# Hand-placed table loads, a mean copy between squares, residual additions on one engine, and operand order in the gate scores

### Which function is being tuned?

```python
yc = (yc - mu) * rsqrt(var + 1e-5) * ln_weight + ln_bias   # over the 192 channels
x = x + gelu(yc)                                           # scan's output plus residual
t = to_tokens(x)
t = t + attention(_ln_t(t))                                # _ln_t: (v - mean) / sqrt(var + eps), over channels
xn = _ln_t(t)
scores = einsum('bsd,de->bse', xn, gate_w) + gate_b        # softmax, best 2 of 4 experts
h = gelu(einsum('bsd,edh->ebsh', xn, w1) + b1)
y = einsum('ebsh,ehd->ebsd', h, w2) + b2                   # summed with the gates, added to t
```

### Which lines change?

The scalar engine's table set with logarithm and exponential is loaded by hand at the start of each norm phase and again after the GELUs. The copy of the second mean stands between the squares of the first and of the second image. The GELUs come before the weights' split. All residual additions are DVE's; POOL had the first two images. In the expert phase the first hidden tile goes operand by operand over both column halves, each with a wait of its own, and the gate scores go through the four 32-row groups before the second operand tile.

```diff
-            w_in, gelu_done, added_first, added_second, stored = (sem(n) for n in (
-                "w_in", "gelu_done", "added_first", "added_second", "stored"))
+            w_in, gelu_done, added, stored = (sem(n) for n in ("w_in", "gelu_done", "added", "stored"))
...
             def means(s):
                 if s >= SETS:
-                    pe.wait_ge(*added((s - SETS + 1) * IMG - 1))
+                    pe.wait_ge(added, (s - SETS + 1) * CS)
...
+            nc.scalar.preload_act_table_set("natural_log_exp_and_others")
             act.wait_ge(ready, 2)
             copy_mean(0)
-            squares(0)
+            squares(0, [0])
             copy_mean(1)
+            squares(0, [1])
...
             invert(1)
+            if x1 is not None:
+                gelu(0)
+                gelu(1)
+                nc.scalar.preload_act_table_set("natural_log_exp_and_others")
             for n in range(len(splits)):
                 split(n)
             if x1 is not None:
-                gelu(0)
-                gelu(1)
                 copy_mean(2)
...
         def _(pool):
-            if x1 is not None:
-                for b in range(IMG):
-                    pool.wait_ge(x_in[b], 2 * DMA)
-                    for i in range(2):
-                        pool.wait_ge(gelu_done, 2 * b + i + 1)
-                        v = xr[i][:, b * L:(b + 1) * L]
-                        nc.gpsimd.tensor_tensor(v, image(i, b), v, ALU.add).then_inc(added_first, 1)
...
             def residual():
-                for b in range(IMG, B):
+                for b in range(B):
                     dve.wait_ge(x_in[b], 2 * DMA)
                     for i in range(2):
                         dve.wait_ge(gelu_done, 2 * b + i + 1)
                         v = xr[i][:, b * L:(b + 1) * L]
-                        nc.vector.tensor_tensor(v, image(i, b), v, ALU.add).then_inc(added_second, 1)
+                        nc.vector.tensor_tensor(v, image(i, b), v, ALU.add).then_inc(added, 1)
...
             def scores():
                 pe.wait_ge(gw_in, 4 * DMA)
-                for c in range(CH):
-                    s, g = divmod(c, CS)
+                for s in range(CH // CS):
                     for i in range(2):
-                        last = nc.tensor.matmul(psc[32 * g:32 * g + 32, s * HALF:(s + 1) * HALF], gw[i][:],
-                                                xy[i][:, c * HALF:(c + 1) * HALF], start=(i == 0), stop=(i == 1))
+                        for g in range(CS):
+                            c = s * CS + g
+                            last = nc.tensor.matmul(psc[32 * g:32 * g + 32, s * HALF:(s + 1) * HALF], gw[i][:],
+                                                    xy[i][:, c * HALF:(c + 1) * HALF], start=(i == 0), stop=(i == 1))
...
+            def first_hidden(b):
+                for i, (w, x) in enumerate(PARTS):
+                    if i == 0:
+                        pe.wait_ge(x_high, 2 * b + 1)
+                    elif i == 2:
+                        pe.wait_ge(x_low, b + 1)
+                    elif i == 4:
+                        pe.wait_ge(xB_low, b + 1)
+                    for half in range(2):
+                        last = nc.tensor.matmul(ph[:, half * HALF:(half + 1) * HALF], w[:, 0, 0:128].bitcast(F32R),
+                                                x[:, bass.ds(b * L + half * HALF, HALF)].bitcast(F32R),
+                                                start=(i == 0), stop=(i == len(PARTS) - 1))
+                last.then_inc(h_full, 1)
...
             def body(b, first):
-                pe.wait_ge(x_low, b + 1)
-                pe.wait_ge(xB_low, b + 1)
+                if not first:
+                    pe.wait_ge(x_low, b + 1)
+                    pe.wait_ge(xB_low, b + 1)
                 for n in range(NE):
-                    hidden(b, n)
+                    if first and n == 0:
+                        first_hidden(b)
+                    else:
+                        hidden(b, n)
```

More of the change, by code:

```diff
@@ L796, in wide_used @@
             return (cen_done, r * B + m + 1) if m < B else (norm_done, r * B + m - B + 1)
-        def added(b):
-            return (added_first, 2 * (b + 1)) if b < IMG else (added_second, 2 * (b + 1 - IMG))
         @block.sync
@@ L812, in _ @@
                 for b in range(B):
-                    sp.wait_ge(*added(b))
+                    sp.wait_ge(added, 2 * (b + 1))
                     for i, (c0, n) in enumerate(CT):
```

### Where does the old version spend its time?

The page is one execution under the profiler, slowest core; times in us unless marked ns, Lnnn a source line. Parts: engine busy times, 40 slices in busy tenths (PEclk is TensorE's granted clock), DMA queues, the critical chain, the costliest instruction groups (busy, mean ns, idle before and its releaser), DMA issues. The chain is left out here.

```text
span 2599.6 us, 26844 instructions
## 1 busy us (share of the span) xinstructions
PE 2274.9 (88%) x9522; PEld 992.9 (38%) x9522; DVE 1680.8 (65%) x1272; ACT 1065.6 (41%) x1195; POOL 1298.1 (50%) x550
## 2 busy tenths in 40 slices
PE   7988899877899788997767489999984999999998
PEld 3432243322433223332221045455430455555554
DVE  4789999999999999999997544554543311111111
ACT  2445454454554455554443544454433221112111
POOL 0689999899998999989994210000002100000000
PEclk9988999999999999999998589999995999999999
DMA  3211111221111211112212142322403011010100
GB/s 88 51 39 41 33 41 35 57 57 33 41 35 45 65 37 41 33 41 57 50 33 62 49 96 49 89 65 57 102 20 101 24 40 49 25 49 24 45 27 12
DMA packets 43315, 126.06 MB, mean 48 GB/s; under 512 B 11241, under 2 KB 12201, under 8 KB 42793
## 3 DMA queue, kind: packets, MB, share of 16 engines
q1 hardware_dynamic: 43176, 124.32, 19.3%
HBM read 32.99 MB, written 9.50 MB: 16 GB/s over the span
## 5 line engine op out<-in xcount | busy, mean ns | idle before, releaser
L704 POOL TENSOR_TENSOR hc<-hst,bc 128x1024 f32<-128x1024 f32 x384 | 909.1, 2388 | 114.1 <-DVE hst L641 111.0
L641 DVE TENSOR_TENSOR_SCAN hst<-pda,dbu 128x1024 f32<-128x1024 f32 x384 | 874.3, 2277 | 7.6 <-DVE dbu L632 6.6
L495 ACT ACTIVATE pda<-pda,a_neg 128x1024 f32<-128x1024 f32 x384 | 416.2, 1086 | 434.2 <-PE pda L328 431.0
L632 DVE TENSOR_TENSOR dbu<-pdtu,bc 128x1024 f32<-128x1024 f32 x384 | 460.9, 1200 | 57.1 <-PE pdtu L315 56.6
L328 PE MATMUL pda<-pdt,sel 128*128 128x512 f32 x768 | 293.3, 464 | 112.9 <-DVE hst L641 112.2
L315 PE MATMUL pdtu<-pdu,sel 128*128 128x512 f32 x768 | 314.1, 491 | 59.8 <-DVE dbu L632 57.8
L356 PE MATMUL py<-hc,ssum 128*32 128x256 f32 x3072 | 348.8, 526 | 15.0 <-POOL hc L704 14.4
L1742 DVE SCALAR_TENSOR_TENSOR termA<-pA,b,gA 128x1024 f32<-128x1024 f32 x16 | 20.5, 1284 | 462.7 <-PE pB L1607 451.6
L1649 ACT ACTIVATE hid<-ph,b 128x1024 f32<-128x1024 f32 x96 | 107.0, 1114 | 452.8 <-PE ph L1591 452.8
L328 PEld LDWEIGHTS pda<-pdt,sel 128*128 128x128 f32 x768 | 120.8, 198 | 371.4 <-DVE hst L641 268.6
L302 PE MATMUL pz<-xy,wbc 128*128 (+1 forms) x480 | 222.9, 551 | 6.4 <-issue 1.6
(11 more groups left out here) (217 smaller groups left out, 2506.6 us busy)
## 6 DMA issues: line engine op xcount, KB each, us to landing
pdt<-tH SPq DMA_DIRECT2D x48, 256.0 KB, 3.6
pdt<-tL SPq DMA_DIRECT2D x48, 256.0 KB, 4.3
pdu<-spW SPq DMA_DIRECT2D x48, 256.0 KB, 4.3
pdu<-spL SPq DMA_DIRECT2D x48, 256.0 KB, 3.9
stack<-hi SPq DMA_DIRECT2D x64, 128.0 KB, 2.4
stack<-lo SPq DMA_DIRECT2D x64, 128.0 KB, 2.4
gA<-gates_scratch SPq DMA_DIRECT2D x16, 512.0 KB, 4.2
udup<-xy SPq DMA_DIRECT2D x24, 256.0 KB, 4.6
```

The source lines that it names most:

```text
L495: nc.scalar.activation(pda[u % 2][:], pda[u % 2][:], ACT.Exp, scale=a_neg[:, g:g + 1]).then_inc(decay_done, 1)
L632: nc.vector.tensor_tensor(dbu[u % 3][:], pdtu[:], bc[:, k, 0, :], ALU.mult).then_inc(dbu_done, 1)
L641: nc.vector.tensor_tensor_scan(o(hst[u % NH_ST]), o(pda[u % 2]), o(dbu[u % 3]), 0.0, ALU.mult, ALU.add).then_inc(scan_done, 1)
L704: nc.gpsimd.tensor_tensor(hc[u % N_HC][:], hst[u % NH_ST][:], bc[:, k, 1, :], ALU.mult).then_inc(hc_done, 1)
```

### How long did it take before?

| what | value |
|---|---|
| median of 3 runs | 2596.24 us (2592.27 to 2600.5) |
| the profiled execution, its own time | 2601.42 us |
| its span in the profile | 2599.6 us |
| busy PE, DVE, ACT, POOL | 88%, 65%, 41%, 50% |
| first norm phase (two rounds) | about 1410.7 to 1497.1 us of the span |
| second norm phase | about 1963.8 to 2012.3 us |
| expert phase | from about 2012.5 us to the end |
| mean granted clock of PE | 0.942 |

### Faster or slower?

Run time went down by 0.79%.

The changed kernel takes 2570.57 us at the median of 7 runs (2562.07 to 2579.76), the kernel before 2596.22 us on the same chip (7 runs, 2585.47 to 2600.5). The ratio is 0.9921, 95% interval 0.9903 to 0.9940: 20.5 us off, between 16 and 25. The medians alone differ by 25.65 us. The profiled execution took 2568.91 us, its span is 2567.1 us, against 2599.6 us.

The account below looks back on a forecast made before the run. Norms are bound by chains through PE, ACT and DVE, with PE the bound from the first expert on. 8.1 + 4.6 + 2.1 + 10.6 = 25.4 us gives 2571 us, with 2563 to 2583 holding it 8 times in 10.

Parts of the forecast that it names:

- Scores in order of operand tiles: Expert phase: 16 score products fall from 16.01 to about 3.9 us, 12.1 us less about 1.5 for the clock, 10.6 net.
- 1.5 us lost to a clock that has not risen: Expert phase: PE reaches the scores before its clock has risen, which takes about 1.5 us from the 12.1 us.
- First hidden tile by operands: Expert phase start: 4 of 12 matmuls run ahead of the low parts, 1.7 us, plus part of the rest: 2.1 us.
- First norm: First norm phase: earlier mean copy, residual additions moved to DVE and one table load together save 8.1 us.
- The earlier mean copy: First norm: second mean copy, put ahead of the second image's squares, starts 2.0 us sooner; everything up to the scaling follows.
- the residual additions and the GELUs' place: First norm: DVE has the first two images added at 1446.6 instead of 1453.39, 6.8 us including the copy's 2.0.
- the exponential's table load: First norm: the last exponential loses its 1.28 us table load; the load before the third is hidden.
- Who adds the residual: First norm: PE idles 13.97 us for POOL's additions, 11.27 us for four; DVE did four multiplications of that shape in 4.60.
- VectorE and GpSimd slowing each other: Named among the more likely misses, of a few us: POOL and DVE slowing each other.
- Second norm: Second norm phase: the same 2.0 us from the mean copy and two exposed table loads of 1.28 us: 4.6 us.
- the two table loads: Second norm: two exposed table loads of 1.28 us each are removed.
- The strongest way to another sign: Expert phase: gappier start leaves PE at 1.2 GHz some 50 us more, giving back 25 us: 2596 or above; called unlikely.

### Why was the prediction right, and which of its steps missed?

The forecast was 2571 us, 25.4 us off; measured were 2570.57 us at the median and a ratio of 0.9921 (16 to 25 us off). The three changed stretches of the traces give 24.57 us. The main cause is in the expert phase, 13.15 us: the 16 gate score products, sorted so that neighbours write different 32-row groups with the same number of rows, take 4.20 us and not 16.01. The two norm phases give 7.21 and 4.21 us. That the median meets the forecast to 0.4 us is in part luck: the changed kernel's runs spread from 2562 to 2580 us, and the steps' errors, from 1.2 us too low to 1.5 us too high, nearly cancel in the sum.

- **Scores in order of operand tiles.** Said: the 16 products run one after the other at full clock in 16.01 us, and four column groups side by side need about 3.9, with 1.5 us lost to a clock that has not risen, 10.6 us net. Measured: 4.20 us; the clock was at 0.51 of full level ahead of them and rose within their first half microsecond, so they gained 11.8 us, and the 1.5 us was not lost. The products' own time was sized about right, their net gain 1.2 us too low, and the reason was incomplete. I read it as groups side by side. With the old order put back alone they took 15.84 us at 0.96 to 1.00 of full clock. With the groups in turn but 128-row and 64-row products alternating they took 12.84 us; with the same alternation and 64 rows for all, 3.78 us. With pairs of equal rows and weights in one group they took 14.83 us. What also has to hold is the same number of rows in neighbours.
- **What the scores' gain ran into.** Not foreseen: VectorE's copy of the scores stood behind its low parts of the later images, and PE waited 1.44 us for it. From the second to the third hidden tile the changed kernel takes 11.28 us and the kernel before 9.80. That took 1.5 us from the forecast's sum: 2.83 us at the first hidden tile and 11.80 at the scores, less 1.48, are the 13.15 us. In both, PE's clock falls to half level in the first result tile (3.46 and 3.68 us for its matmuls). The changed kernel with the old score order alone had no such fall (1.98 us) and took 8.14 us; against it the new order is worth 8.5 us, against the kernel before 10.3. What brings that fall stays open: it came with the copy's wait and without it.
- **First hidden tile by operands.** Said 2.1 us; 2.83 us. Four matmuls ran ahead as told (1.7 us). The next four wait for the first tile's low part alone: they started 3.56 us into the phase, where the old order started its first matmul at 4.72 us, behind both tiles' low parts. That is 1.16 us, and the forecast had 0.4 for it.
- **First norm.** Said 8.1 us; 7.21 us. The earlier mean copy gave 2.27 us (said 2.0), the residual additions and the GELUs' place 4.73 (said 4.8), the exponential's table load 1.28 (said 1.28). 1.3 us went at the very start of the phase: the first mean's 16 matmul records took 3.79 us at half clock after the change and 2.49 us before. Kernels with the same code up to there ran it in 2.06 us in four other profiles and in 3.79 us in one, so it is the state in which the scan leaves the clock and not the change. In four profiles with the same norm code the phase took 75.72 to 79.26 us, 7.2 to 10.8 us less than with the norms of before; the 8.1 us lies inside that.
- **Who adds the residual.** Right, and tested: with GpSimd adding the first two images again the second round's mean starts 3.58 us later. The forecast also named VectorE and GpSimd slowing each other as a likely miss. VectorE's additions weren't slowed by GpSimd's low parts of the weights: each took 1.21 us throughout. GpSimd paid, 4.99 us for 2.78.
- **Second norm.** Said 4.6 us; 4.21 us. The copy 2.26, the two table loads 1.29 and 1.28, less 0.61 us for variance matmuls that ran at a lower clock. The Trainium skill, "ScalarE: Activation LUTs", What ACT_TABLE_LOAD costs, gives 1283 ns for the load itself, which is the trace's 1.28 us, and 2.66 us with a drain for each switch; by that the two would have given about 5.3 us, an estimate. Here the logarithm ended, the load took 1.28 us, the exponential started 0.02 us behind it, and taking it away gave 1.29 us: the drain isn't in the chain.
- **The strongest way to another sign** was a clock that stays at the 1.2 GHz level for some 50 us in the expert phase. It rose in the first half microsecond of the scores after the change, as it had within their first microsecond before it (0.60 from 2023.0 to 2023.5 us, then 1.00), and the last 548.35 us took the same time in both traces.

What neither trace explains is the scan: unchanged code took 7.43 us less in this pair of profiles, at a mean granted clock of 0.97 against 0.95 up to 1395 us. A pair of spans would have given 32.5 us to the change; only the cut into stretches keeps that out.

### What carries over to other kernels?

Where small matmuls fill the array in column groups, put those of different groups next to each other and sort them by their number of rows as well: one loop turned inside out made 16 products 3.8 times faster (16.01 to 4.20 us), and alternating 128 and 64 rows gave most of that back (12.84 us). Look at who reads the result next before counting such a gain: here an engine's unrelated work stood in front of it, and 1.5 us of 12 went there. In a chain with idle engines, the price of a slow engine's additions, a copy behind others' squares or a table load can be read from the timeline one by one, and they add up.

### What did the runs show of the hardware?

- Matmuls into different 32-row groups overlapped only with equal numbers of rows: 12.84 us alternating between 128 and 64 rows, 3.78 us with 64 for all, at 0.975 us for a step.
- When GpSimd and VectorE both add from SBUF, both lose: some 3.3 us an addition on either engine, where VectorE needs 1.21 us alone and GpSimd 2.36 us beside VectorE multiplications with one operand in PSUM. But two GpSimd subtractions that started under running VectorE additions slowed themselves only (4.99 us for 2.78).
- PE's clock fell to half level in the first result tile in the kernels before and after (3.68 and 3.46 us for its matmuls) and not in the changed kernel with the old score order (1.98 us). What decides that is open.
- The same scan code, up to the same instruction, took from 1398.9 to 1410.9 us in the profiles of this study. Gains below some 10 us can't be read from two single times of this kernel.
